# A four-layer graph network on one core: first group reordered, own body for the seventh pass

**Profiler page.** The page is one execution under the profiler, slowest core; times in us unless marked ns, Lnnn a source line. Parts: engine busy times, 40 slices in busy tenths (PEclk is TensorE's granted clock), DMA queues, the critical chain, the costliest instruction groups (busy, mean ns, idle before and its releaser), DMA issues.

```text
span 574.6 us, 12231 instructions
## 1 busy us (share of the span) xinstructions
PE 538.0 (94%) x4044; PEld 514.6 (90%) x4044; DVE 500.5 (87%) x1213; ACT 420.4 (73%) x937; POOL 466.1 (81%) x575
## 2 busy tenths in 40 slices
PE   5569999999999999999999999999999999978983
PEld 5569999999999999999999999999999999968873
DVE  3776889989899898989899899998899898998666
ACT  5457678687886879777876879768886978755563
POOL 1998899888989799888989899888989898662153
PEclk9969999999999999999999999999999999998997
DMA  8712201422122401333114400323104201101001
GB/s 277 263 56 75 92 20 38 140 99 73 37 63 103 163 18 37 110 97 104 37 42 123 164 19 19 127 73 128 37 18 146 92 2 24 51 2 74 0 1 73
DMA packets 25222, 44.73 MB, mean 78 GB/s; under 512 B 3184, under 2 KB 3824, under 8 KB 25200
## 3 DMA queue, kind: packets, MB, share of 16 engines
q1 hardware_dynamic: 24336, 43.79, 23.6%
q10 hardware_dynamic: 864, 0.66, 0.4%
HBM read 36.05 MB, written 8.39 MB: 77 GB/s over the span
## 4 chain that ended last, share of the span: by engine, by line
PE 84%; DVE 7%; issue 3%; POOL 3%; ACT 2%; DMA 1%; ACTq 0%; DVEq 0%; POOLq 0%
PE pair L260 15%; PE pair L262 15%; PE pair L261 15%; PE ring L260 12%; PE ring L262 12%; PE ring L261 12%; PE ring L325 2%; DVE stats L1012 1%; PE ring L349 1%; DVE ring L1092 1%; POOL adj_lo L781 1%; DMA P<-w_dram 1%; DVE X L1097 1%; DVE nod_lo L1050 1%; POOL rstd L796 1%
## 5 line engine op out<-in xcount | busy, mean ns | idle before, releaser
L579 ACT ACTIVATE X<-X,nmr,rstd 128x256 f32<-128x256 f32 x192 | 103.4, 592 | 59.5 <-POOL nmr L805 59.4
L796 POOL TENSOR_TENSOR rstd<-powin,minus_half 128x2 f32<-128x2 f32 (+1 forms) x128 | 107.4, 842 | 41.4 <-DVE nmean L1018 41.3
L1012 DVE BATCH_NORM_STATS2 stats<-X 128x6 f32<-128x512 f32 x128 | 89.7, 706 | 1.2
L260 PE MATMUL ring<-adj_hi,nod_lo 128*128 128x256 f32 x256 | 75.2, 294 | 13.7 <-DVE nod_lo L1045 11.1
L262 PE MATMUL ring<-adj_hi,nod_hi 128*128 128x256 f32 x256 | 74.0, 289 | 0.0
L261 PE MATMUL ring<-adj_lo,nod_hi 128*128 128x256 f32 x256 | 74.0, 289 | 0.0
L260 PE MATMUL ring<-W_hi,fea_lo 128*128 128x256 f32 x256 | 72.8, 284 | 0.1
L1004 DVE TENSOR_TENSOR fea_lo<-ring,fea_hi 128x512 fp32r<-128x512 f32 x96 | 63.7, 683 | 9.6 <-ACT fea_hi L500 9.2
L262 PE MATMUL ring<-W_hi,fea_hi 128*128 128x256 f32 x256 | 71.8, 281 | 0.0
L261 PE MATMUL ring<-W_lo,fea_hi 128*128 128x256 f32 x256 | 71.5, 279 | 0.0
L500 ACT ACTIVATE fea_hi<-ring 128x512 fp32r<-128x512 f32 x96 | 56.5, 590 | 16.5 <-PE ring L262 11.1
(11 more groups left out here) (109 smaller groups left out, 2047.5 us busy)
## 6 DMA issues: line engine op xcount, KB each, us to landing
adj_in<-adjT_dram SPq DMA_DIRECT2D x64, 256.0 KB, 2.8
xT_in<-xT_dram SPq DMA_DIRECT2D x32, 256.0 KB, 4.0
X<-x_dram SPq DMA_DIRECT2D x32, 256.0 KB, 2.6
out_dram<-X SPq DMA_DIRECT2D x32, 256.0 KB, 2.0
P<-wk_dram SPq DMA_DIRECT2D x3, 256.0 KB, 8.1
P<-w_dram SPq DMA_DIRECT2D x2, 256.0 KB, 7.8
X<-bk_dram SPq DMA_DIRECT2D x3, 128.0 KB, 7.5
P<-w_dram ACTq DMA_DIRECT2D x1, 256.0 KB, 4.0
```

Of the source, the lines that this page charges most:

```text
L260: mm(o, lhs(1, t, i), rhs(0, t), start=t == 0, stop=False)
L579: last = nc.scalar.activation(nodes(X[min(l + 1, 3)][g])[:, t, :], nodes(X[l][g])[:, t, :], ACT.Identity, scale=rstd[l][g][:, t:t + 1], bi ...
L796: tt(rstd[l][g][:, 0:n], powin[l][g][:, 0:n], minus_half[:, 0:n], ALU.pow).then_inc(rstd_ready[l], 1)
L1012: nc.vector.bn_stats(stats[l][g][:, :], by_turns(X[l][g])).then_inc(st_ready[l], 1)
```

**Old kernel.**

| what | us |
|---|---|
| time, median of three runs | 575.95 (572.93 to 576.3) |
| the profiled execution's own time | 576.36 |
| its span, first to last instruction | 574.6 |
| PE busy, of the span | 538.0 (94%) |
| DVE busy | 500.5 (87%) |
| POOL busy | 466.1 (81%) |
| ACT busy | 420.4 (73%) |

**Computes.**

```python
x = _layernorm(x + _L0_gnn_ref(x, adj, L0_gnn_W, L0_gnn_b), axis=-1)    # A(xW+b) / row sums of A
x = _layernorm(x + _L1_gnn_ref(x, adj, L1_gnn_kernel), axis=-1)         # relu((A x) W), masked
x = _layernorm(x + _L2_gnn_ref(x, adj, L2_gnn_kernel, L2_gnn_bias), axis=-1)  # relu(D^-1/2 (A+I) D^-1/2 x W + b)
x = _layernorm(x + _L3_gnn_ref(x, adj, ...), axis=-1)  # attention: exp(leaky(...)) * A, three hops, relu
```

**Change tried.** What it does:

- **Loads.** x of group 0 is loaded right behind adj, then W1 alone (`w1_loaded`), then xT of group 1, then the other weights and biases.
- **W1 is split alone** (`w1_hi` on ScalarE, `w1_lo` on VectorE, ahead of the first `sums0`). s4 waits for `w1_ready`, and s6(0, k) for `w_ready`. `weights_hi` stands on ScalarE behind `x1_hi(0, 0)`, `weights_lo` on VectorE behind `x1_lo(0, 0)` and the last `first_y0`.
- **Residual on VectorE.** In the first group `first_y0` takes the place of ScalarE's `z0` and GpSimd's `y0`: two instructions per graph read `pair`, scale by `rinv` and add x + b0. s2(2), s2(3) and the first s1 wait for it. Counts of `z0_ready` are lowered by four accordingly.
- **Short root.** In the first group GpSimd takes the root of the two variance columns and of the two degree columns in two instructions.
- **TensorE, first group.** Three of the four s1 of group 1 stand between s3(0) and s3(1), the fourth ahead of s5(0); before, two stood ahead of s5(0) and two ahead of s5(3).
- **ScalarE, first group.** adj_hi(0) and (1) ahead of h_hi(0); then adj_hi(2), (3), h_hi(1) to (3), `w1_hi`, four xT_hi, x1_hi(0), `weights_hi`, x1_hi(1).
- **Seventh pass.** `late_iteration` is a body of its own on four engines, with the same steps as before in another order. `last_iteration` has a few steps exchanged. The loop's body is the same.

The diff, cut to its core:

```diff
-        rstdm_ready = sem("rstdm_ready")
+        rstdm_ready, dinv_ready = sem("rstdm_ready"), sem("dinv_ready")
...
+        w1_loaded, w1_hi_ready, w1_ready = sem("w1_loaded"), sem("w1_hi_ready"), sem("w1_ready")
...
-        staged = [(W1, slice(0, F), nodes(P0[1])), (W2, slice(0, F), nodes(P0[2])),
+        W1_in = nodes(P0[1])
+        staged = [(W2, slice(0, F), nodes(P0[2])),
...
-        c_loads = [(P0[1], w1), (P0[2], w2), (P0[3], wk[0]), (P1[1], wk[1]), (P1[2], wk[2])]
+        c_loads = [(P0[2], w2), (P0[3], wk[0]), (P1[1], wk[1]), (P1[2], wk[2])]
...
-            for load in (load_xT, load_adj):
+            for load in (load_xT, load_adj, load_x):
                 for g in range(SLOTS):
                     load(g, 0, before=False)
+            sp.dma_start(P0[1][:, 0:C], w1).then_inc(w1_loaded, 16)
+            for g in range(SLOTS):
+                load_xT(g, 1)
             for tile, dram in c_loads:
                 sp.dma_start(tile[:, 0:C], dram).then_inc(c_loaded, 16)
             sp.dma_start(b2_bc[:, :], b2.to_broadcast([P, F])).then_inc(c_loaded, 16)
             for t in range(3):
                 sp.dma_start(bk_in[t], bk[:, t * F:(t + 1) * F].to_broadcast([P, F])).then_inc(c_loaded, 16)
-            for g in range(SLOTS):
-                load_x(g, 0, before=False)
-            for g in range(SLOTS):
-                load_xT(g, 1)
...
-                    pe.wait_ge(z0_ready, count(2 + g // 2, 0))
+                    pe.wait_ge(y_ready[0][2 + g // 2], 1)
...
-            def s2(g, kn):
+            def s2(g, kn, first=False):
                 pe.wait_ge(h_ready, count(min(2 * g + 1, 3), kn))
                 pe.wait_ge(adj_ready, count(g, kn))
                 if g >= 2:
-                    pe.wait_ge(z0_ready, count(g - 2, kn))
+                    if first:
+                        pe.wait_ge(y_ready[0][g - 2], 1)
+                    else:
+                        pe.wait_ge(z0_ready, count(g - 2, kn - 1))
...
-                pe.wait_ge(w_ready, 1)
+                pe.wait_ge(w1_ready, 1)
...
+                if g == 0:
+                    pe.wait_ge(w_ready, 1)
...
             def first_iteration():
-                s2(0, 0)
+                s2(0, 0, first=True)
                 attention_vectors()
-                s2(1, 0)
-                s2(2, 0)
-                s2(3, 0)
+                s2(1, 0, first=True)
+                s2(2, 0, first=True)
+                s2(3, 0, first=True)
                 s3(0, 0, first=True)
+                s1(0, 1, first=True)
+                s1(1, 1, first=True)
+                s1(2, 1, first=True)
                 s3(1, 0, first=True)
                 s4(0, 0)
                 s4(1, 0)
...
                 s3(3, 0, first=True)
                 s4(2, 0)
                 s4(3, 0)
-                s1(0, 1, first=True)
-                s1(1, 1, first=True)
+                s1(3, 1, first=True)
                 s5(0, 0, first=True)
                 s5(1, 0, first=True)
                 s5(2, 0, first=True)
-                s1(2, 1, first=True)
-                s1(3, 1, first=True)
                 s5(3, 0, first=True)
...
+            def late_iteration(k):
+                s6(0, k)
+                s6(1, k)
+                s6(2, k)
+                s2(0, k + 1)
+                s6(3, k)
+                s7(0, k)
+                s2(1, k + 1)
+                s2(2, k + 1)
+                s2(3, k + 1)
...
+            def w1_hi():
+                act.wait_ge(w1_loaded, 16)
+                copy(W1[0][:, :, :], W1_in).then_inc(w1_hi_ready, 1)
...
+            def first_power(g):
+                pool.wait_ge(nm_ready[0], g + 1)
+                tt(rstd[0][g][:, 0:2], powin[0][g][:, 0:2], minus_half[:, 0:2], ALU.pow).then_inc(rstd_ready[0], 1)
+
+            def first_degree_power(g):
+                pool.wait_ge(deg_ready, g + 1)
+                tt(rstd[0][g][:, 2:4], powin[0][g][:, 2:4], minus_half[:, 0:2], ALU.pow).then_inc(dinv_ready, 1)
...
+                first_power(0)
+                first_degree_power(0)
                 norm0(0, 0)
-                power(0, 1, 0)
+                first_power(1)
+                first_degree_power(1)
...
+            def first_y0(g):
+                dve.wait_ge(rinv0_ready, g + 1)
+                dve.wait_ge(first_xb_ready, g + 1)
+                for t in range(2):
+                    half = nodes(X0[g])[:, t, :]
+                    last = stt(half, pair[g % 2][:, t, 0:F], rinv[g][:, t:t + 1], half, ALU.mult, ALU.add)
...
+            def w1_lo():
+                dve.wait_ge(w1_hi_ready, 1)
+                tt(W1[1][:, :, :], W1_in, W1[0][:, :, :], ALU.subtract).then_inc(w1_ready, 1)
...
                 h_lo_part(2, 0)
                 h_lo_part(3, 0)
+                w1_lo()
+                sums0(0, 0)
                 first_x_bias(0)
+                first_x_bias(1)
+                first_y0(0)
                 attention_constants()
                 sums0(1, 0)
-                sums0(2, 0)
-                first_x_bias(1)
-                first_x_bias(2)
                 statistics(0, 0, 0)
                 variance_eps(0, 0, 0)
+                first_y0(1)
+                sums0(2, 0)
                 statistics(0, 1, 0)
+                first_x_bias(2)
+                first_x_bias(3)
                 variance_eps(0, 1, 0)
+                sums0(3, 0)
+                first_y0(2)
+                x1_lo(0, 0)
+                first_y0(3)
                 weights_lo()
                 statistics(0, 2, 0)
+                x1_lo(1, 0)
                 variance_eps(0, 2, 0)
-                sums0(3, 0)
-                x1_lo(0, 0)
-                x1_lo(1, 0)
-                first_x_bias(3)
...
-            iteration(GROUPS - 2, ahead=False)
+            late_iteration(GROUPS - 2)
```

509 lines of the change are left out of this document (385 added, 124 removed).

**Estimate beforehand.** PE was taken to bound the loop, leaving only the ends to win: 5.2 us in the first group plus 2.0 in the seventh pass, 7.2 off the 575.95 median, so 568.8 us, range 565.0 to 573.0.

**Outcome.** Run time went down by 1.5%.

The changed kernel takes **567.49 us** (median of 4 runs, 566.34 to 568.33); the kernel before, beside it, 576.12 (572.93 to 577.14). The ratio is **0.985, 95% interval 0.982 to 0.988**: 8.6 us faster, where 7.2 were predicted. The profiled execution took 566.34, with a span of 564.5 us.

The account below looks back on a forecast made before the run.

Parts of the forecast that it names:

- Loads: First group: x there at 12.5 to 14.5 instead of 18.0, last weight landing near 23, no cost to ScalarE's splits.
- Residual: First group: two VectorE instructions of 0.48 us, 0.96 per graph, 3.8 in all; work leaves ScalarE and GpSimd.
- Root: First group on GpSimd: two roots at 0.70 instead of one at 1.03, 0.4 us more ahead of each norm0.
- The walk: First group's new orders stepped through with estimated lengths: s3(0) at 27.9 instead of 32.01, end at 54.6 instead of 60.45.
- my upper bound: First group: 7.0 us gained, if GpSimd's normalisations take 1.1 as in the loop.
- the deduction: First group: 0.65 us taken off the walk's 5.85 for a slow clock in the first matmuls, leaving 5.2.
- Seventh pass: VectorE's new order brings xd_lo(2) 1.3 us earlier and the wait ahead of s11(3) goes; 2.0 in all, bounds 0 and 5.7.
- the open third point: Seventh pass: whether xd_lo(0), 1.81 us, meets GpSimd again; 0.9 to win, none, or as much to lose.
- the 0.7 for a shorter slow stretch: Seventh pass: 0.7 us of the 2.0, for fewer PE matmuls at the low clock and the question of xd_lo(0).
- Last pass: Last pass and end: same work with steps exchanged, waits as before; 0, within 0.5 us either way.
- Collisions: Rival, first group: adds wait for whole GpSimd halves, s3(0) at 30.3, head gains 2.8, total 572.2 us; 20%.
- The seventh pass did not close: Rival, seventh pass: it closes wholly, PE neither waiting nor running slow; gains 5.2 + 5.7, total 565.0 us; 15%.

Follow-up runs that it names:

- x_late: The changed kernel with the first group's loads in the order of before; 570.36 us, ratio 0.987 (0.980 to 0.995).
- full_root: The changed kernel with one root of four columns per graph of the first group, as before, instead of two of two; one run, 567.49 us.
- old_last: The changed kernel with the last pass in the order of before; 566.12 us, ratio 0.985 (0.981 to 0.989).
- after_again: The changed kernel measured once more, with no edit; 566.42 us, ratio 0.985 (0.982 to 0.989).
- head_only: The changed kernel's first group, with the seventh and last pass in the orders of before; 569.26 us, ratio 0.990 (0.986 to 0.994).
- late_xd: The changed kernel with VectorE's last third of the seventh pass in another order; 569.27 us, ratio 0.991 (0.988 to 0.994).

**Why the prediction was right.**

**Loads**: right as far as they went. The last weight was issued at 19.25 and landed about 4 later; ScalarE came to the splits at 26.71 and waited for none. But I gave x the merit, and x_late shows it belongs to xT of the second group.

**Residual**: 0.86 a graph for the 0.96 predicted. **Root**: 0.4 more was said; from the start of the root to the normalisation it is 0.17 more (1.39 for 1.22 in full_root), and taking it off gained nothing.

**The walk**: s3(0) at 27.58 (said 27.9), s2(2) and s2(3) at 20.99 and 23.46 (20.1 and 22.7), no gap from there to s3(1) (so said), a wait of 1.27 for xd_lo(0) (said 1.4). The gap ahead of s3(0) was 2.44 and not the 3 to 4 given as a sign, since s2(3) ended 0.9 later than in the walk: W1's split ended at 17.24 and not at 16.6, and the two adds behind it took 2.76 for 2.4. The next two adds made up for it with 1.27 for 2.4. The expected wait of 1.8 for x1_lo(3) was not there, because the chain behind slot 3 kept up, with normalisations of 1.09 where the walk had 1.5 to 2.7; and in the profile of the change no product of the head ran slow. Head 7.0, my upper bound, for 5.2. Over the seven runs with the same head it is 5.5 to 7.0, median 6.05; my walk before the deduction said 5.85.

**Seventh pass**: the stretch in the earlier trace rows starts 0.70 late, so the pass was 66.92 long and not 66.22; the predicted sum does not use it. q(3) ended at 496.7, 50.2 us into the pass (predicted 504.5 in the old time, 51.0 in), no wait ahead of s11(3), a wait ahead of s5(2): the mechanism as said. xd_lo(2) ended at 506.5, 60.0 into the pass for 62.4 before, so 2.4 earlier and not 1.3: the open third point went well, xd_lo(0) took 0.86 in place of 1.81. But in the first profile the slow stretch stayed (4.47 us), so that the 2.4 are nearly all waits (1.50 + 0.79), and the 0.7 for a shorter slow stretch did not come. The 2.4 lies near the 2.0 partly by luck.

**Last pass**: no gain, as said. The 0.8 seen is not the order's (old_last). That its waits stand as before was not quite right: those ahead of the products with alpha grew by 0.33 and 0.88, and the sum of the late passes is 0.7 to 0.9 above that of old_last.

**Sum**: 7.2 said; 8.6 by the medians. In the second comparison (after_again) it is 575.91 - 566.42 = 9.5. The two first profiles differ by 10.1 in span; that of before, 576.36, lies above three of its four timed runs, and that of after is the shortest of its four, so the difference of two single profiles overstates it. Where the miss of 1.4 lies depends on the count. By the traces the head gave 6.05 (the median of seven) for 5.2, and the two late passes together 3.1 to 3.3 for 2.0. By the medians of runs timed side by side the head gave 5.1 (head_only) and the seventh pass 3.1 (old_last). So the late passes were put too low by about 1 us in both counts; the head was put too low by the traces, and by the medians it was not (the interval of head_only, 0.986 to 0.994, holds both 5.1 and 6.05).

**Rivals.** Collisions are real, yet no dearer than in the sum: the four adds took 2.76 + 1.27 = 4.0 us for the 4.8 carried, and the normalisation beside the second pair lost 1.05. One add took 1.77, over the 1.5 that was named as a sign, but s3(0) did not come after 30. The seventh pass did not close; late_xd shows that closing it alone loses more behind it.
